# One half of the batch after the other in a pairwise bilinear kernel: more product buffers, sums six halves late, every second add by DMA, a GpSimd chunk in every second half

## The chip, the cores and the metric

The kernel runs on one core of a Trainium2 chip. The metric is the device time of one launch in microseconds (us), the median of the runs shown. Engines carry the names of the profile: PE (TensorE), DVE (VectorE), ACT (ScalarE), POOL (GpSimd), SP (SyncE, which only issues transfers here).

## The reference

The input is r_x [2048, 32, 64] (batch, fields, embedding) and a kernel [64, 496, 64], both float32. For each of the 496 pairs of fields (r < c) and each batch row one number comes out:

```
row, col = np.triu_indices(num_fields, k=1)
p = x[:, row]
q = x[:, col]
out = jnp.einsum('bni,oni,bno->bn', p, kernel, q)
```

So for a pair, x[r] goes through a 64x64 matrix, the result is multiplied element by element with x[c], and the 64 products are summed.

## The kernel before

The embedding lies on the partitions and two fields stand on top of each other (128 partitions = 2 fields x 64), so x is 16 tiles "x 0" to "x 15". The work is 68 **jobs**, in an order written out by hand. A **quad** job (g, k), of which there are 56, takes the two fields of tile k as movers and the four fields of group g: eight pairs. There are eight **pair** jobs and four **diag** jobs for the pairs that are left. Each job is done for two **halves** of the batch (b = 0, 1, 1024 rows each), which gives 136 halves of jobs; the text calls one of these "a half". `HALVES` before is job by job, both b of a job one after the other.

A half consists of **chunks** of 512 batch rows: four for a quad (two h, two c), two for a pair or a diag, 496 in all. For each chunk:

- PE makes t = W x in PSUM, in one of `TBUF` = 3 buffers `tps`, by eight matmuls (each shows as two records, so 16 records a chunk). It waits until the chunk three earlier was multiplied.
- DVE multiplies t with the fields of the other side (`mult`, or an x tile for a pair) and writes the products to SBUF: `prod0` for h = 0, `prod1` for h = 1 (L352).
- For a quad, POOL then adds prod1 to prod0 (L237, one instruction of 128x2048). `prod0` has `H0BUF` = 4 buffers of a half each, `prod1` has `H1BUF` = 3. PE waits for the add three quads earlier before the first h = 1 chunk.
- PE sums the products over the partitions with a matmul by ones into `rps` (L305, again 16 records), `SUM_LAG` = 3 halves after the half's own chunks. The text calls 16 records, whether a chunk or a sum, one **unit** of PE: there are 496 + 136 = 632.

Sixteen halves share one accumulation in `rps`. ACT then copies its two rows to `sums` and stores them, one after the other (L210, L212); this is all that ACT does. All loads are issued by SP in program order. x tiles are loaded whole (14 places for 16 tiles, two are reloaded), weights once a job into `WBUF` = 8 places, the multipliers into two places, one set of 2 MiB at a time. Ahead of the first chunk PE does `WARM` = 16 small matmuls (L314).

Of the kernel before, what the change touches and what calls it, by code (L numbers as in the profile page):

```python
# [6 lines left out]
BATCH = 2048  # L7
FIELDS = 32
E = 64
# [4 lines left out]
XSLOTS = XT - 2  # L14
GROUPS = FIELDS // 4
TBUF = 3
H0BUF = 4
H1BUF = 3
WBUF = 8
PLACES = 16  # L20
SUM_LAG = 3
SCRATCH = 4096
WARM = 16
# [6 lines left out]
DIAG = [(14, 15, 0, 1), (2, 3, 4, 5), (6, 7, 8, 9), (10, 11, 12, 13)]  # L30


def quads(g, first, end):
    return [("quad", g, k) for k in range(first, end)]


JOBS = (quads(7, 0, 2) + [("pair", 7)] + quads(7, 2, 4) + [("diag", 0)] + quads(7, 4, 9) + [("pair", 6)]
        + quads(7, 9, 14) + [("pair", 5)] + quads(6, 0, 6) + [("pair", 4)] + quads(6, 6, 12)
        + [("diag", 1)] + quads(5, 0, 6) + [("pair", 3)] + quads(5, 6, 10) + [("diag", 2)] + quads(4, 0, 6)
        + [("pair", 2)] + quads(4, 6, 8) + quads(3, 0, 4) + [("diag", 3)] + quads(3, 4, 6) + quads(2, 0, 4)  # L40
        + [("pair", 1)] + quads(1, 0, 2) + [("pair", 0)])
NJ = len(JOBS)
HALVES = [(n, b) for n in range(NJ) for b in range(2)]
GROUPS_OF_SUMS = -(-len(HALVES) // PLACES)
# [6 lines left out]
MULTIPLIERS = [("quad", 7, 0), ("diag", 0, 1), ("quad", 6, 1), ("diag", 1, 0), ("quad", 5, 1), ("diag", 2, 0),  # L51
               ("quad", 4, 1), ("quad", 3, 0), ("diag", 3, 1), ("quad", 2, 1), ("quad", 1, 0)]


def chunks_of(job):
    return QUAD_CHUNKS if job[0] == "quad" else PLAIN_CHUNKS


def chunks_before(m):
    return sum(len(chunks_of(JOBS[n])) for n, _ in HALVES[:m])  # L60


def quads_before(m):
    return sum(JOBS[n][0] == "quad" for n, _ in HALVES[:m])


def x_slot(k):
    return k if k < XSLOTS else k - 2
# [8 lines left out]
def multiplier_of(job):  # L77
    return next(i for i, (kind, n, _) in enumerate(MULTIPLIERS) if (kind, n) == job[:2])


def last_half_of(multiplier):
    return max(m for m, (n, _) in enumerate(HALVES)
               if JOBS[n][0] != "pair" and multiplier_of(JOBS[n]) == multiplier)


def nth_in_slot(multiplier, b):

    return sum(slot == MULTIPLIERS[multiplier][2] and (i, b) != (0, 0)
               for i, (_, _, slot) in enumerate(MULTIPLIERS[:multiplier + 1]))


def build(nc, x, xm, w, out):
# [4 lines left out]
    with ctx:  # L97
# [6 lines left out]
        xs = sb("xs", [128, XSLOTS, BATCH])  # L104
        mult = sb("mult", [128, 2, 2, BATCH])
        weights = sb("weights", [128, WBUF, 256])

        prod0 = sb("prod0", [128, H0BUF, 2, 2, CH])
        prod1 = sb("prod1", [128, H1BUF, 2, 2, CH])
# [6 lines left out]
        x_loaded = [[sem(f"x_{k}_half_{b}_loaded") for b in range(2)] for k in range(XT)]  # L116
        mult_loaded = [[sem(f"multipliers_{s}_half_{b}_loaded") for b in range(2)] for s in range(2)]
# [6 lines left out]
        prod_ready = sem("prod_ready")  # L124
        added = sem("added")
        half_summed = sem("half_summed")
        sums_copied = sem("sums_copied")
        sums_stored = [sem(f"sums_{s}_stored") for s in range(2)]
# [3 lines left out]
        @block.sync  # L132
        def _(sp):
            def load_weights(n):
                slot = n % WBUF
                if n >= WBUF:

                    sp.wait_ge(t_ready, chunks_before(2 * (n - WBUF) + 2))
                width = 256 if JOBS[n][0] == "quad" else 128
                sp.dma_start(weights[:, slot, 0:width], w[n, :, 0:width]).then_inc(weights_loaded[slot], 16)  # L140

            def load_x(k, b):
                part = slice(b * HB, (b + 1) * HB)
                sp.dma_start(xs[:, x_slot(k), part], x[k, :, part]).then_inc(x_loaded[k][b], 16)  # L144

            def load_multiplier(i, b):
                part = slice(b * HB, (b + 1) * HB)
                slot = MULTIPLIERS[i][2]
                sp.dma_start(mult[:, slot, :, part], xm[i, :, :, part]).then_inc(mult_loaded[slot][b], 16)

            def reload_multiplier(i):

                before = max(p for p in range(i) if MULTIPLIERS[p][2] == MULTIPLIERS[i][2])
                sp.wait_ge(prod_ready, chunks_before(last_half_of(before) + 1))
                for b in range(2):
                    load_multiplier(i, b)

            load_weights(0)

            for h, c in QUAD_CHUNKS:  # L160
                part = slice(c * CH, c * CH + CH)
                if h == 0:
                    sp.dma_start(xs[:, x_slot(0), part], x[0, :, part]).then_inc(first_x_loaded[c], 16)  # L163
                sp.dma_start(mult[:, 0, h, part], xm[0, :, h, part]).then_inc(first_mult_loaded[h][c], 16)  # L164
            load_x(0, 1)
            load_multiplier(0, 1)
            load_weights(1)
            load_x(1, 0)
            load_x(1, 1)
            for n in range(2, 5):  # L170
                load_weights(n)
            for k in (14, 15, 2, 3):
                for b in range(2):
                    load_x(k, b)
            for n in range(5, WBUF):
                load_weights(n)
            for i in range(2):
                load_multiplier(1, i)
            for k in range(4, 6):
                for b in range(2):  # L180
                    load_x(k, b)
            for k in range(6, XSLOTS):
                if k >= XT - 4 and x_slot(k + 2) == k:

                    sp.wait_ge(prod_ready, chunks_before(2 * JOBS.index(("pair", 7)) + 2))
                    sp.wait_ge(t_ready, chunks_before(2 * JOBS.index(("diag", 0)) + 2))
                for b in range(2):
                    load_x(k, b)
            due = {}
            for i in range(2, len(MULTIPLIERS)):  # L190
                before = max(p for p in range(i) if MULTIPLIERS[p][2] == MULTIPLIERS[i][2])
                due[i] = HALVES[last_half_of(before)][0]
            todo = sorted(due)
            for n in range(WBUF, NJ):
                load_weights(n)
                while todo and due[todo[0]] <= n - WBUF:
                    reload_multiplier(todo.pop(0))
            for i in todo:
                reload_multiplier(i)

        @block.scalar
        def _(act):
            def store(group):

                act.wait_ge(half_summed, min(PLACES * (group + 1), len(HALVES)))
                for row in range(2):
                    if group:

                        act.wait_ge(sums_stored[row], 16 * group)
                    nc.scalar.activation(sums[:, row, :], rps[:, row, :], ACT.Copy).then_inc(sums_copied, 1)  # L210
                    act.wait_ge(sums_copied, 2 * group + row + 1)
                    act.dma_start(out[group, row], sums[:, row, :]).then_inc(sums_stored[row], 16)  # L212

            for group in range(GROUPS_OF_SUMS):
                store(group)
            for row in range(2):
                act.wait_ge(sums_stored[row], 16 * GROUPS_OF_SUMS)

        @block.gpsimd
        def _(pool):  # L220
# [10 lines left out]
            for m, (n, b) in enumerate(HALVES):  # L231
                if JOBS[n][0] == "quad":

                    pool.wait_ge(prod_ready, chunks_before(m) + 4)
                    into = prod0[:, m % H0BUF].rearrange("p c a n -> p (c a n)")
                    other = prod1[:, quads_before(m) % H1BUF].rearrange("p c a n -> p (c a n)")
                    nc.gpsimd.tensor_tensor(into, into, other, ALU.add).then_inc(added, 1)  # L237

        @block.tensor
        def _(pe):  # L240
            def x_part(row, k, b, c):
                at = b * HB + c * CH
                return xs[E * row:E * row + E, x_slot(k), at:at + CH]


            def full_chunk(slot, k, h, b, c, buf):

                for row in range(2):
                    for q in range(4):
# [3 lines left out]
                                                x_part(row, k, b, c), start=True, stop=True)  # L253
                return last

            def diag_chunk(slot, j, b, c, buf):
                for row in range(2):
                    for q in range(4):
                        last = nc.tensor.matmul(tps[32 * q:32 * q + 32, buf, row, :],  # L259
                                                weights[E * row:E * row + E, slot, 32 * q:32 * q + 32],  # L260
                                                x_part(row, DIAG[j][2 * row + q // 2], b, c), start=True, stop=True)
                return last

            def half(m):
                n, b = HALVES[m]
# [52 lines left out]
            for m in range(len(HALVES)):  # L318
                half(m)
                if m >= SUM_LAG:  # L320
                    sum_half(m - SUM_LAG)
# [100 lines left out]
```

## Time and profile before

| | us |
|---|---|
| runs shown | 586.16, 586.76, 585.68; median 586.16 |
| the profiled execution's own time | 586.17 |
| its span, first to last instruction | 584.4 |
| PE busy / DVE busy / POOL busy / ACT busy | 571.9 / 562.9 / 510.9 / 12.1 |

The span is what the trace shows; about 1.8 us of the time lie outside it. PE's busy time is modelled from its pipelined matmuls and says little on how full it is; how long PE takes for a unit when nothing holds it is read from a stretch where no engine holds it.

### The profile page before, as it was taken

What the parts mean: (1) busy time and instruction counts of PE and PEld (TensorE: products, weight loads), DVE (VectorE), ACT (ScalarE), POOL (GpSimd) and SP (SyncE); (2) the same over time, 40 slices, a digit from 0 to 9 for tenths busy, and PEclk for the clock granted to TensorE, in tenths of its full rate; (3) what the DMA queues carried; (4) which work ended last, traced back from release to release, by engine and by line L of the source; (5) the groups of instructions that cost most, each with busy time, mean ns of one, the idle gap of its engine ahead of it and who ended that gap; (6) DMA issues with size and microseconds to landing.
All of it is one profiled execution on the core that took longest, in us unless ns stands there. A gap on an engine that the chain in (4) does not pass through costs nothing.

```text
span 584.4 us, 21350 instructions
## 1 busy us (share of the span) xinstructions
PE 571.9 (98%) x10144; PEld 179.1 (31%) x10144; DVE 562.9 (96%) x496; ACT 12.1 (2%) x19; POOL 510.9 (87%) x123
## 2 busy tenths in 40 slices
PE   7999999999999999999999999999999999999996
PEld 3233323333323332332222332322233223332332
DVE  3999999999999999998999999899999999999995
ACT  0000000000000000000000000000000000000000
POOL 2867999699699969997899889689988998799975
PEclk9999999999999999999999999999999999999999
DMA  8999701000500001005400001530010402440011
GB/s 295 399 408 343 274 29 34 20 18 13 194 22 12 21 17 56 11 20 174 177 19 16 21 11 56 191 132 11 20 52 13 163 20 56 151 150 2 2 38 38
DMA packets 23510, 54.06 MB, mean 93 GB/s; under 512 B 2304, under 2 KB 11008, under 8 KB 23424
## 3 DMA queue, kind: packets, MB, share of 16 engines
q1 hardware_dynamic: 20832, 47.98, 23.3%
q10 hardware_dynamic: 2592, 4.72, 2.2%
q8 instruction: 80, 1.31, 1.0%
q14 instruction: 6, 0.05, 0.0%
HBM read 47.97 MB, written 4.72 MB: 90 GB/s over the span
## 4 chain that ended last, share of the span: by engine, by line
PE 74%; DVE 17%; DMA 4%; POOL 2%; POOLq 1%; ACT 1%; SPq 1%; issue 0%; ACTq 0%; DVEq 0%
PE tps L251 57%; DVE prod L352 17%; PE rps L305 16%; DMA mult<-x_multipliers 4%; POOL prod L237 2%; PE tps L259 1%; POOLq L97 1%; ACT sums L210 1%; SPq L164 0%; ACTq L212 0%; SPq L163 0%; SPq L144 0%; SPq L140 0%; DVEq L350 0%
## 5 line engine op out<-in xcount | busy, mean ns | idle before, releaser
L237 POOL TENSOR_TENSOR prod<-prod 128x2048 f32<-128x2048 f32 x112 | 510.0, 4609 | 65.6 <-DVE prod L352 65.6
L352 DVE TENSOR_TENSOR prod<-tps,mult 128x1024 f32<-128x1024 f32 x464 | 526.3, 1225 | 14.2 <-PE tps L251 8.3
L251 PE MATMUL tps<-xs,weights 64*32 64x512 f32 x7680 | 463.3, 592 | 5.4 <-DVE prod L352 3.3
L251 PEld LDWEIGHTS tps<-xs,weights 64*32 64x32 f32 x7680 | 128.1, 106 | 313.8 <-DVE prod L352 218.7
L305 PE MATMUL rps<-prod,ones_quad 64*32 64x512 f32 x1792 | 119.8, 589 | 1.1 <-POOL prod L237 1.0
L305 PEld LDWEIGHTS rps<-prod,ones_quad 64*32 64x32 f32 x1792 | 35.0, 107 | 63.0 <-issue 59.1
L352 DVE TENSOR_TENSOR prod<-tps,xs 128x1024 f32<-128x1024 f32 x32 | 37.4, 1227 | 0.0
L305 PE MATMUL rps<-prod,ones_pair 64*32 64x512 f32 x384 | 25.4, 589 | 0.0
L210 ACT ACTIVATE sums<-rps 128x512 f32<-128x512 f32 x18 | 10.8, 600 | 569.1 <-PE rps L305 565.3
L259 PE MATMUL tps<-xs,weights 64*32 64x512 f32 x256 | 15.4, 589 | 0.0
L305 PEld LDWEIGHTS rps<-prod,ones_pair 64*32 64x32 f32 x384 | 7.6, 107 | 13.0 <-issue 13.0
L259 PEld LDWEIGHTS tps<-xs,weights 64*32 64x32 f32 x256 | 5.1, 106 | 8.6 <-issue 6.1
L314 PE MATMUL rps<-ones_quad 128*32 128x62 f32 x32 | 3.5, 311 | 1.8 <-POOL ones_pair L228 1.8
L314 PEld LDWEIGHTS rps<-ones_quad 128*32 128x32 f32 x32 | 3.3, 175 | 1.8 <-POOL ones_pair L228 1.8
L210 ACT ACT_TABLE_LOAD x1 | 1.3, 1283 | 0.7 <-PEq L407 0.7
L226 POOL MEMSET ones_quad<- 32x1 f32 x4 | 0.4, 92 | 0.2
L221 POOL MEMSET ones_quad<- 128x62 f32 x1 | 0.2, 152 | 0.3 <-POOLq L407 0.3
L407 POOL MEMSET const-float32-0.0<- 128x1 f32 x1 | 0.1, 104 | 0.2 <-issue 0.2
L228 POOL MEMSET ones_pair<- 128x1 f32 x1 | 0.1, 104 | 0.1
L222 POOL MEMSET ones_pair<- 128x62 f32 x1 | 0.2, 151 | 0.0
L407 POOL MEMSET const-bfloat16-1.0<- 128x1 bf16 x1 | 0.1, 107 | 0.0
L407 POOL MEMSET const-uint8-127<- 128x1 uint8 x1 | 0.1, 107 | 0.0
(1 smaller groups left out, 0.1 us busy)
## 6 DMA issues: line engine op xcount, KB each, us to landing
mult<-x_multipliers SPq DMA_DIRECT2D x21, 1024.0 KB, 8.2
xs<-x_t SPq DMA_DIRECT2D x31, 512.0 KB, 13.7
weights<-w_t SPq DMA_DIRECT2D x56, 128.0 KB, 2.7
sums_t<-sums ACTq DMA_DIRECT2D x18, 256.0 KB, 2.0
mult<-x_multipliers SPq DMA_DIRECT2D x4, 256.0 KB, 5.1
weights<-w_t SPq DMA_DIRECT2D x12, 64.0 KB, 1.8
xs<-x_t SPq DMA_DIRECT2D x2, 256.0 KB, 4.4
```

Of the source, the lines that this page charges most:

```text
L97: with ctx:
L210: nc.scalar.activation(sums[:, row, :], rps[:, row, :], ACT.Copy).then_inc(sums_copied, 1)
L221: nc.gpsimd.memset(ones_quad[:, :], 0.0).then_inc(ones_zeroed, 1)
L222: nc.gpsimd.memset(ones_pair[:, :], 0.0).then_inc(ones_zeroed, 1)
L226: nc.gpsimd.memset(ones_quad[32 * q:32 * q + 32, 30 + q % 2:31 + q % 2], 1.0).then_inc(ones_ready, 1)
L237: nc.gpsimd.tensor_tensor(into, into, other, ALU.add).then_inc(added, 1)
L251: last = nc.tensor.matmul(tps[32 * q:32 * q + 32, buf, row, :], weights[E * row:E * row + E, slot, at:at + 32], x_part(row, k, b, c), star ...
L259: last = nc.tensor.matmul(tps[32 * q:32 * q + 32, buf, row, :], weights[E * row:E * row + E, slot, 32 * q:32 * q + 32], x_part(row, DIAG[j ...
L305: last = nc.tensor.matmul(rps[32 * q:32 * q + 32, row, :], ones[E * row:E * row + E, 30 - 2 * place:62 - 2 * place], prod0[E * row:E * row ...
L314: nc.tensor.matmul(rps[0:32, 1, 0:62], ones_quad[:, 0:32], ones_quad[:, :], start=True, stop=True)
L352: nc.vector.tensor_tensor(into, tps[:, i % TBUF], multiplier(job, h, b, c), ALU.mult).then_inc(prod_ready, 1)
L407: nc = bacc.Bacc("TRN2", target_bir_lowering=False, num_devices=1, dynamic_dma_scratch_size=SCRATCH)
```

## The change

The half of the batch becomes the outer loop: all 68 jobs for b = 0, then all for b = 1. The order of jobs comes from a rule (`jobs_in_order`), with the pairs and diags spread evenly among the quads. The x tiles are only 1024 wide (16 places, each reloaded once for b = 1), the multipliers are three places of 1 MiB, and weights are loaded once a half: 136 weight loads in place of 68. SP issues the loads in an order sorted by when the place is free and by when it is needed (`LEAD` = 8 halves ahead).

`prod0` has 9 buffers and `prod1` 5. The sum of a half is issued `SUM_LAG` = 6 halves later, less towards the end. Of the 112 quad halves (counted n = 0 to 111), those with n odd from 9 on have their add done by a DMA that accumulates SBUF into SBUF, issued on POOL's queue (52 of them). Those with n even from 4 on have their chunk (h, c) = (0, 0) copied from PSUM by ACT and multiplied by POOL in SBUF instead of by DVE (54 of them). POOL keeps 60 adds. The last store's second row is copied by DVE and stored by SP. The 16 small matmuls are gone, and the DMA scratch is 8192 in place of 4096.

```diff
-H0BUF = 4
-H1BUF = 3
+P0BUF = 9
+P1BUF = 5
 WBUF = 8
+MBUF = 3
-SUM_LAG = 3
-SCRATCH = 4096
-WARM = 16
+SUM_LAG = 6
+LEAD = 8
+SCRATCH = 8192
...
-HALVES = [(n, b) for n in range(NJ) for b in range(2)]
+HALVES = [(job, b) for b in range(2) for job in jobs_in_order(b)]
...
+DMA_ADDS = {m for n, m in enumerate(QUADS) if n >= 8 and n % 2 == 1}
+GPSIMD_MULTIPLIES = {m for n, m in enumerate(QUADS) if n >= 4 and n % 2 == 0}
+
+def by_gpsimd(m, h, c):
+    return (h, c) == (0, 0) and m in GPSIMD_MULTIPLIES
...
+def lag_of(m):
+    return min(SUM_LAG, max(1, (NH - 1 - m) // 2 + 1))
...
+                    if by_gpsimd(m, h, c):
+                        act.wait_ge(t_ready, i + 1)
+                        nc.scalar.activation(prod0[:, m % P0BUF, c], tps[:, i % TBUF], ACT.Copy).then_inc(taken, 1)
...
+                        pool.wait_ge(taken, gpsimd_before(i + 1))
+                        nc.gpsimd.tensor_tensor(into[:, c], into[:, c], multiplier(m, h, c),
+                                                ALU.mult).then_inc(multiplied, 1)
...
+                    if m in DMA_ADDS:
+                        pool.dma_start(total, other, accum_op=ALU.add).then_inc(dma_added[buf], 16)
+                    else:
+                        nc.gpsimd.tensor_tensor(total, total, other, ALU.add).then_inc(added, 1)
...
-                    if (h, c) == (1, 0) and quads_before(m) >= H1BUF:
-
-                        pe.wait_ge(added, quads_before(m) - H1BUF + 1)
+                    if (h, c) == (1, 0) and quads_before(m) >= P1BUF:
+
+                        wait_for_add(QUADS[quads_before(m) - P1BUF])
...
-            for _ in range(WARM):
-                nc.tensor.matmul(rps[0:32, 1, 0:62], ones_quad[:, 0:32], ones_quad[:, :], start=True, stop=True)
...
+            dve.wait_ge(half_summed, NH)
+            dve.wait_ge(sums_stored[1], 16 * (GROUPS_OF_SUMS - 1))
+            nc.vector.tensor_copy(sums[:, 1, :], rps[:, 1, :]).then_inc(sums_copied[1], 1)
```

On POOL, before, from its set-up of the ones to its end (prod is prod0 or prod1):

```order
L226 MEMSET ones_quad 32x1 x4
L228 MEMSET ones_pair 128x1
L237 ISA
L237 TENSOR_TENSOR prod<-prod 128x2048 x112
L97 UNCONDITIONAL_BRANCH
```

And on POOL after the change, from the same place on:

```order
L347 TENSOR_TENSOR prod<-prod 128x2048 x4
L333 TENSOR_TENSOR prod<-prod,mult 128x1024
L347 TENSOR_TENSOR prod<-prod 128x2048 x2
L333 TENSOR_TENSOR prod<-prod,mult 128x1024
L347 TENSOR_TENSOR prod<-prod 128x2048 x2
L333 TENSOR_TENSOR prod<-prod,mult 128x1024
L347 TENSOR_TENSOR prod<-prod 128x2048
L345 DMA prod<-prod 128x2048
L333 TENSOR_TENSOR prod<-prod,mult 128x1024
L347 TENSOR_TENSOR prod<-prod 128x2048
L345 DMA prod<-prod 128x2048
```

From the ninth quad half on, POOL's queue repeats multiply, add, DMA issue for every two quad halves.

On PE, before, the last rows of its queue (tps rows are chunks of 8 instructions each, rps rows are sums):

```order
L251 MATMUL tps<-xs,weights 32x512 x32
L305 MATMUL rps<-prod,ones_quad 32x512 x8
L251 MATMUL tps<-xs,weights 32x512 x16
L305 MATMUL rps<-prod,ones_quad 32x512 x8
L251 MATMUL tps<-xs,weights 32x512 x16
L305 MATMUL rps<-prod,ones_quad 32x512 x16
L305 MATMUL rps<-prod,ones_pair 32x512 x16
```

And after the change:

```order
L360 MATMUL tps<-xs,weights 32x512 x32
L427 MATMUL rps<-prod,ones_quad 32x512 x16
L360 MATMUL tps<-xs,weights 32x512 x16
L427 MATMUL rps<-prod,ones_quad 32x512 x16
L360 MATMUL tps<-xs,weights 32x512 x16
L427 MATMUL rps<-prod,ones_quad 32x512 x8
L427 MATMUL rps<-prod,ones_pair 32x512 x16
```

The last quad half is the x32 row; its sum, behind a DMA add now, is the x8 row behind the last chunks, with only the two pairs' sums after it. At its other end PE's queue now starts with 26 chunks before the first sum, where it was 16 (`L360 MATMUL tps<-xs,weights 32x512 x208` against `L251 MATMUL tps<-xs,weights 32x512 x128`).

## Rows read from the trace of the kernel before

**Rows 1.** The page: busy time of the engines; DMA queues with packets, MB, share.

```profile
PE 571.9 (98%) x10144; PEld 179.1 (31%) x10144; DVE 562.9 (96%) x496; ACT 12.1 (2%) x19; POOL 510.9 (87%) x123
q1 hardware_dynamic: 20832, 47.98, 23.3%
q10 hardware_dynamic: 2592, 4.72, 2.2%
```

**Rows 2.** Waits: engine line, waited for, us in total, times, longest.

```profile
PEld tps L251 <- DVE prod L352: 218.7, 378, 2.1
POOL prod L237 <- DVE prod L352: 65.6, 13, 10.2
DVE prod L352 <- PE tps L251: 8.3, 4, 7.1
DVE prod L352 <- DMA mult<-x_multipliers: 5.0, 3, 1.8
```

**Rows 3.** Timeline of quad halves: start, length, engine, line, operation.

```profile
298.85 13.67 DVE L352 TENSOR_TENSOR prod<-tps,mult 128x1024 f32<-128x1024 f32 x12
300.74 3.88 PE L251 MATMUL tps<-xs,weights 64*32 64x512 f32 x64
...
303.52 0.18 PEld L251 LDWEIGHTS tps<-xs,weights 64*32 64x32 f32 x16 [0.91 <-DVE prod L352]
...
305.27 3.88 PE L251 MATMUL tps<-xs,weights 64*32 64x512 f32 x64
```

**Rows 4.** Timeline of pair halves.

```profile
207.31 1.07 PE L305 MATMUL rps<-prod,ones_quad 64*32 64x512 f32 x16
208.17 1.93 PE L251 MATMUL tps<-xs,weights 64*32 64x512 f32 x32
...
209.89 1.07 PE L305 MATMUL rps<-prod,ones_quad 64*32 64x512 f32 x16
```

**Rows 5.** Timeline of a quad half behind pair halves.

```profile
30.79 3.64 PE L251 MATMUL tps<-xs,weights 64*32 64x512 f32 x64
31.96 13.67 DVE L352 TENSOR_TENSOR prod<-tps,mult 128x1024 f32<-128x1024 f32 x12
...
33.24 0.28 PEld L251 LDWEIGHTS tps<-xs,weights 64*32 64x32 f32 x16 [0.57 <-DVE prod L352]
```

**Rows 6.** Timeline of the start.

```profile
5.54 4.04 PE L251 MATMUL tps<-xs,weights 64*32 64x512 f32 x64 [0.25 <-DMA xs<-x_t]
...
7.15 4.62 DVE L352 TENSOR_TENSOR prod<-tps,mult 128x1024 f32<-128x1024 f32 x4 [7.15 <-PE tps L251]
...
11.00 2.81 PE L251 MATMUL tps<-xs,weights 64*32 64x512 f32 x48 [1.42 <-DMA xs<-x_t]
...
13.57 13.67 DVE L352 TENSOR_TENSOR prod<-tps,mult 128x1024 f32<-128x1024 f32 x12 [1.80 <-DMA mult<-x_multipliers]
```

**Rows 7.** Busy time by windows: PE, PEld, DVE, ACT, POOL, then clock, DMA share, GB/s.

```profile
0.00:10.00 10.00, 7.55 (x96) 4.28 (x96) 2.85 (x3) 1.28 (x1) 0.92 (x11) 1.00 0.76 239
10.00:20.00 10.00, 7.75 (x128) 1.77 (x128) 8.20 (x8) 0.00 (x0) 6.29 (x2) 1.00 1.04 408
```

**Rows 8.** Groups of page part 5, and DMA issues of part 6.

```profile
L210 ACT ACTIVATE sums<-rps 128x512 f32<-128x512 f32 x18 | 10.8, 600 | 569.1 <-PE rps L305 565.3
...
sums_t<-sums ACTq DMA_DIRECT2D x18, 256.0 KB, 2.0
```

**Rows 9.** Timeline of POOL near the end: four adds on end.

```profile
559.08 18.23 POOL L237 TENSOR_TENSOR prod<-prod 128x2048 f32<-128x2048 f32 x4 [4.60 <-DVE prod L352]
```

**Rows 10.** Timeline: SP's issue of two multiplier loads, one weights load, and DVE behind.

```profile
268.92 1.55 SPq L149 DMA_DIRECT2D mult<-x_multipliers  x2
...
271.89 0.34 SPq L140 DMA_DIRECT2D weights<-w_t  x1
...
275.10 1.23 DVE L352 TENSOR_TENSOR prod<-tps,mult 128x1024 f32<-128x1024 f32 x1 [1.63 <-DMA mult<-x_multipliers]
```

**Rows 11.** Timeline of the end.

```profile
578.24 1.93 PE L305 MATMUL rps<-prod,ones_pair 64*32 64x512 f32 x32
...
580.27 0.60 ACT L210 ACTIVATE sums<-rps 128x512 f32<-128x512 f32 x1 [20.91 <-PE rps L305]
...
581.29 0.60 ACT L210 ACTIVATE sums<-rps 128x512 f32<-128x512 f32 x1 [0.42 <-ACT sums L210]
581.91 0.34 ACTq L212 DMA_DIRECT2D sums_t<-sums  x1
```

More of the change, by code:

```diff
@@ new lines, with jobs_in_order @@
+LEAD = 8
+SCRATCH = 8192
+DIAG = [(12, 13, 14, 15), (8, 9, 10, 11), (4, 5, 6, 7), (0, 1, 2, 3)]
+PLAIN = [("pair", 7), ("diag", 0), ("pair", 6), ("diag", 1), ("pair", 5), ("pair", 4), ("diag", 2), ("pair", 3),
+         ("pair", 2), ("diag", 3), ("pair", 1), ("pair", 0)]
+def jobs_in_order(b):
+    quads = [("quad", g, k) for g in range(FIELDS // 4 - 1, 0, -1)
+             for k in (range(2 * g) if b == 0 else range(2 * g - 1, -1, -1))]
+    spread = len(PLAIN) if b == 0 else len(PLAIN) - 1
+    out = []
+    for n, job in enumerate(quads, 1):
+        out.append(job)
+        out += [PLAIN[i] for i in range(len(PLAIN)) if min((i + 1) * len(quads) // spread, len(quads)) == n]
+    return out
@@ L55, in chunks_of @@
-def chunks_of(job):
-    return QUAD_CHUNKS if job[0] == "quad" else PLAIN_CHUNKS
+def chunks_of(m):
+    return QUAD_CHUNKS if HALVES[m][0][0] == "quad" else PLAIN_CHUNKS
+CHUNKS = [(m, h, c) for m in range(NH) for h, c in chunks_of(m)]
+QUADS = [m for m in range(NH) if HALVES[m][0][0] == "quad"]
 def chunks_before(m):
-    return sum(len(chunks_of(JOBS[n])) for n, _ in HALVES[:m])
+    return sum(len(chunks_of(p)) for p in range(m))
 def quads_before(m):
-    return sum(JOBS[n][0] == "quad" for n, _ in HALVES[:m])
@@ L67, in x_slot, with gpsimd_before, dve_before, gpsimd_adds_before @@
-def x_slot(k):
-    return k if k < XSLOTS else k - 2
+    return sum(q < m for q in QUADS)
+DMA_ADDS = {m for n, m in enumerate(QUADS) if n >= 8 and n % 2 == 1}
+GPSIMD_MULTIPLIES = {m for n, m in enumerate(QUADS) if n >= 4 and n % 2 == 0}
+def by_gpsimd(m, h, c):
+    return (h, c) == (0, 0) and m in GPSIMD_MULTIPLIES
+def gpsimd_before(i):
+    return sum(by_gpsimd(*chunk) for chunk in CHUNKS[:i])
+def dve_before(i):
+    return i - gpsimd_before(i)
+def gpsimd_adds_before(m):
+    return sum(q < m and q not in DMA_ADDS for q in QUADS)
@@ L71, in movers_of, with dma_adds_before @@
+def dma_adds_before(m, buf):
+    return sum(q < m and q in DMA_ADDS and n % P1BUF == buf for n, q in enumerate(QUADS))
 def movers_of(job):
@@ L74, in movers_of, with multiplier_of, halves_with_multiplier, halves_with_mover @@
     return (job[2] if job[0] == "quad" else 2 * job[1],)
[L77 to L89, printed above, removed]
+MULTIPLIERS = []
+for job, b in HALVES:
+    if job[0] != "pair" and job[:2] + (b,) not in MULTIPLIERS:
+        MULTIPLIERS.append(job[:2] + (b,))
+def multiplier_of(m):
+    job, b = HALVES[m]
+    return MULTIPLIERS.index(job[:2] + (b,))
+def halves_with_multiplier(i):
+    return [m for m in range(NH) if HALVES[m][0][0] != "pair" and multiplier_of(m) == i]
+def halves_with_mover(k, b):
+    return [m for m in range(NH) if HALVES[m][1] == b and k in movers_of(HALVES[m][0])]
+def half_with_pair_multiplier(k, b):
+    return HALVES.index((("pair", k // 2), b)) if k % 2 else None
+def loads_in_order():
+    out = []
+    for m in range(1, NH):
+        out.append((m - WBUF, m, ("weights", m)))
+    for k in range(XT):
+        for b in range(2):
+            if (k, b) == (0, 0):
+                continue
+            users = halves_with_mover(k, b) + ([half_with_pair_multiplier(k, b)] if k % 2 else [])
+            free = -1
+            if b:
+                free = max(halves_with_mover(k, 0) + ([half_with_pair_multiplier(k, 0)] if k % 2 else []))
+            out.append((max(free, min(users) - LEAD), min(users), ("x", k, b)))
+    for i in range(1, len(MULTIPLIERS)):
+        free = halves_with_multiplier(i - MBUF)[-1] if i >= MBUF else -1
+        need = halves_with_multiplier(i)[0]
+        out.append((max(free, need - LEAD), need, ("multiplier", i)))
+    return [what for _, _, what in sorted(out)]
+def lag_of(m):
+    return min(SUM_LAG, max(1, (NH - 1 - m) // 2 + 1))
 def build(nc, x, xm, w, out):
@@ L146, in load_multiplier, with wait_for_products @@
[L146 to L156, printed above, removed]
+            def wait_for_products(m):
+                end = chunks_before(m + 1)
+                sp.wait_ge(prod_ready, dve_before(end))
+                if gpsimd_before(end):
+                    sp.wait_ge(multiplied, gpsimd_before(end))
@@ L162, in _ @@
                 if h == 0:
-                    sp.dma_start(xs[:, x_slot(0), part], x[0, :, part]).then_inc(first_x_loaded[c], 16)
+                    sp.dma_start(xs[:, 0, part], x[0, :, part]).then_inc(first_x_loaded[c], 16)
                 sp.dma_start(mult[:, 0, h, part], xm[0, :, h, part]).then_inc(first_mult_loaded[h][c], 16)
[L165 to L199, printed above, removed]
+            for what in loads_in_order():
+                if what[0] == "weights":
+                    load_weights(what[1])
+                elif what[0] == "x":
+                    load_x(what[1], what[2])
+                else:
+                    load_multiplier(what[1])
+            sp.wait_ge(sums_copied[1], GROUPS_OF_SUMS)
+            sp.dma_start(out[GROUPS_OF_SUMS - 1, 1], sums[:, 1, :]).then_inc(sums_stored[1], 16)
+            sp.wait_ge(sums_stored[1], 16 * GROUPS_OF_SUMS)
         @block.scalar
@@ L369 @@
     xt = xf.reshape(XT, 2 * E, BATCH)
-    xm = np.zeros((len(MULTIPLIERS), 2 * E, 2, BATCH), x.dtype)
-    for i, (kind, n, _) in enumerate(MULTIPLIERS):
+    first = [p[:2] for p in MULTIPLIERS if p[2] == 0]
+    xm = np.zeros((len(first), 2 * E, 2, BATCH), x.dtype)
+    for i, (kind, n) in enumerate(first):
         if kind == "quad":
```

234 lines of the change are left out of this document (140 added, 94 removed).

## Prediction

> **What bounds the kernel now.** The page's busy line comes first [rows 1]: PE 98%, DVE 96%, POOL 87%. Three full engines; the waits tell which one the others wait for. PE's weight loads waited for DVE 378 times, 218.7 us together, and POOL waited 65.6 us for DVE, while DVE waited for anyone a handful of times [rows 2]. So in most of the span DVE is the engine the others stand behind. The timeline of quad halves shows the rate [rows 3]: DVE does 12 chunks in 13.67 us; with the last one's own 1.225 us taken off, that is 12.44 / 11 = 1.131 us a chunk. PE's four chunks of a quad half start at 300.74 and again at 305.27: 4.53 us a half, which is 4 x 1.131. PE's loads sit 0.91 us before DVE frees a buffer.
>
> How fast is PE when DVE doesn't hold it? A pair half has two chunks (2.26 us of DVE) and three units of PE, and there its sums start at 207.31 and 209.89 [rows 4]: 2.58 us, or 0.858 us a unit. So a quad half is 4.53 us by DVE and 5 x 0.858 = 4.29 us by PE, a pair or diag half 2.26 against 2.58. POOL's add is 18.23 / 4 = 4.56 us on end [rows 9], which is also more than 4.29: POOL would be the next wall at once. Check: 112 x 4.53 + 24 x 2.58 = 569 us, and start, end and the multiplier waits make up the other 15 of 584.4.
>
> **What the change does, part by part.**
>
> *DVE.* 54 chunks go: 442 are left, and a copy. A pair of quad halves costs DVE 7 x 1.131 = 7.92 us, PE 8.58. DVE is no longer the wall.
>
> *Does PE reach 0.858 with only three PSUM buffers?* PE may start a chunk when the one three earlier is free. In one row it did that behind pair halves [rows 5]: four chunks in 3.64 us (3 x 0.858 plus the last one's 1.07), though its weight load waited to 33.24 for DVE. DVE had started that chunk's predecessor at 31.96, 1.17 us after PE at 30.79, and freed it 1.28 us later: 2.45 us, where three units are 2.57. The margin is 0.12 us. Inside a half of four DVE chunks DVE falls back 0.27 us a chunk, 0.82 us by the last, but then a sum lies between (3.43 us for three chunks and a sum), so 2.45 + 0.82 = 3.27 still fits; the next half has one chunk less and clears it. I take no loss here.
>
> *ACT's copy of 128x1024* is not in the trace. ACT's 128x512 copy takes 0.60 us [rows 8]; the bounds are 0.60 and twice that, 1.20, and I take 1.05. Even 1.20 gives 1.17 + 1.20 + 0.05 = 2.42 us, under 2.57. But the stores sit in ACT's queue: a store waits for a sum, then takes two copies and two issues, about 2.05 us from the sum's end (580.27 to 581.29 between the copies [rows 11]). Where the next half has an ACT chunk (three of the eight stores inside the run) the chunk three later comes about 0.8 us late: 2.4 us.
>
> *POOL.* For two quad halves: an add 4.56, a multiply of half the width, and a DMA issue D. The multiply isn't in the trace: bounds 2.28 (half the add, since the add has the same two inputs) and 4.56; I take 2.29, as it moves half the elements. 6.85 + D against 8.58 leaves 1.73 us for D. The nearest rows are SP's issues, 0.34 us for a small and 1.55 / 2 = 0.78 for a 1 MiB one behind another [rows 10]; the far end is the 4.56 us of the add that it replaces. Software on POOL writes it, for two reads and a write, so I take 1.0, and it is hidden. What is behind it in POOL's queue is the next multiply and add. Both are needed only 5 quad halves later, when PE reuses prod1: PE must wait there from about 13 us of lag on. Halves 4 to 7, with two adds and a multiply per two, lag 2 x (11.4 - 8.6) = 5.7 us, covered.
>
> *The DMA add* is not in the trace either. The load queue moved 47.98 MB in 23.3% of 584.4 us [rows 1], 2.84 us a MB on all 16 engines, 2.98 a MiB. The add reads 2 MiB and writes 1. Bounds: one stream, 2.98; three, 8.93. It is nearest to two, the reads, as a copy's write goes along with its read: 5.95 us. Beside it a store of 256 KB lands in 2.0 us [rows 8], of which 0.75 is moving: 1.25 fixed, so 7.2 us from issue to landing. Latency is no matter inside the run (needed some 16 us after its issue). Load: 52 x 5.95 = 309 us; loads grow by 8.3 MB of weights to 56.3 MB, 160 us; stores 13. Together 482 of 565: 85%. The Trainium skill ("Collectives: The Full Stack", "The bandwidth ceiling") has a reducing DMA limited by its two source reads at half a copy's rate, some 16 GB/s for each engine's output. By that figure, as an estimate, the add would take 4.1 us, the tail below would shrink by 1.8 us, and the sum with it; no row here shows it.
>
> *Loads.* The multiplier waits (5.0 us [rows 2]) go: a set has at least 5 halves between its place falling free and its use, 21 us against 6.2 us for two 1 MiB loads (268.92 to 275.10 [rows 10]). x tiles have 8 halves. *Start.* Before, half 1's products began at 13.57, for lack of multipliers [rows 6]; now half 1 is a new x tile, behind 2.5 MiB: 3.0 MB with itself. 239 GB/s over the first 10 us and 408 after [rows 7] bring it at 11.5, or 12.5 with what is issued behind it; plus one unit and the handover that is 13.6 again. I keep 13.57.
>
> *The small matmuls gone.* PE's first chunk, at 5.54 [rows 6], ran at 1.00 of full clock by the profile, 2.4 GHz [rows 7]. If the four chunks of half 0 ran at the lower level, 1.2 GHz, they would take 4 x 1.72 and end at 12.6; DVE would finish them near 13.8, behind a cover of 13.57. Bounds 0 and 1.2 us, I take 0. The Trainium skill ("TensorE: Matmul & The Clock Gate", Part 1) says the array's clock starts at half and is released by activity. By that rule the whole 1.2 us would be added; by the row, nothing.
>
> **The sum.** DVE has done half 3 at 13.57 + 12 x 1.131 = 27.1. No sums are due until half 6 is through, so PE could only wait for DVE: nine more DVE chunks (one of ten is POOL's) end at 37.3; chunk 25 goes in three chunks before, at 33.9, and ends at 34.8. From there 632 - 26 = 606 units x 0.858 = 520: 554.8. Stores 2.4: 557.2. *Tail*: count from the start of quad half 110. Half 111 starts at 6 units = 5.15, its products are ready at 5.15 + 2.57 + 1.07 + 0.9 + 1.2 = 10.9, the DMA add is issued by 11.9 and lands at 19.1. PE has other work for 18 units = 15.4, then waits 3.7: 560.9. After the last unit's end (0.2) came 4.2 us to 584.4, with two copies in a row [rows 11]; DVE's copy beside ACT's saves 1.0. Span 564.3. The profiled execution lay 1.77 outside its span (586.17 against 584.4) and equals the median: **566 us**, 3.4% faster.
>
> **Rivals.**
> - *DMA engines become the wall* (the other side). From the first DMA add, about 50 us in, 139 us of loads and stores remain. At 8.93 us an add: 50 + 464 + 139 + 7 = 660 us. It decides from 52 x T = 584 - 50 - 139 - 7 on, T = 7.5 us. For it: the engines are 85% taken by my value, and x reloads crowd at the change of b. Against: a copy already reads and writes at once.
> - *POOL becomes the wall*: D over 1.73. With 2.5 it is 52 x 0.77 = 40 us, less 13 of lag that the buffers take: 27 more, 593 us. It turns slower than before at D = 2.4. For it: no POOL issue in the trace; against: SP's 0.34 to 0.78.
> - *The handover eats the gain*: the margin of 0.12 us fails and PE loses 0.1 to 0.2 us a quad half, 11 to 22 us: 577 to 588. For it: the weight loads wait at nearly every chunk [rows 2]; against: rows 5, where a wait cost nothing.
>
> **Chances.** PE-bound as summed 0.60, own range 559 to 573; handover 0.13; DMA wall 0.14; POOL wall 0.13, the last two partly mild (between 573 and 585). By 0.2%, about what a measurement can tell here: faster 0.77, same 0.03, slower 0.20. The range takes in a mild POOL or DMA wall: 558 to 592.
>
> **What would show it.** Right: sums of quad halves 4.29 us apart for long stretches, DVE idle 7 to 8%, PE's waits short; ACT copies near 1.05 us; POOL idle before some adds; one PE wait of 3 to 4 us at the end. Wrong: POOL busy without a gap and PE waiting for adds means D; DMA share near 1 and PE waiting for DMA adds or weights means T; quad halves of 4.4 to 4.5 us with PE waiting for DVE or ACT means the handover.

## The result

The changed kernel takes 576.47 us (median of four runs, 575.64 to 578.12) against 586.37 us for the kernel before beside it: a ratio of 0.9835, 95% interval 0.9814 to 0.9856. That is 1.7% faster; 3.4% and 566 us were forecast. The time lies inside the forecast range (558 to 592), but the gain is half of what was forecast.

The page of the changed kernel, its busy line and DMA queues (q0 is new: the adds that POOL issues):

```profile
PE 553.8 (96%) x10112; PEld 230.5 (40%) x10112; DVE 509.8 (89%) x443; ACT 66.8 (12%) x72; POOL 452.2 (79%) x177
q0 software_dynamic: 7488, 54.53, 48.0%
q1 hardware_dynamic: 30768, 56.37, 29.4%
q10 hardware_dynamic: 2448, 4.46, 2.1%
q8 instruction: 80, 1.31, 0.9%
```

Against [rows 1], DVE fell from 96% of the span to 89%, POOL from 87 to 79, and the span is 574.3 us. Its groups carry the durations that the prediction had only bounds for:

```profile
L347 POOL TENSOR_TENSOR prod<-prod 128x2048 f32<-128x2048 f32 x60 | 275.7, 4598 | 43.8 <-DVE prod L461 42.5
L333 POOL TENSOR_TENSOR prod<-prod,mult 128x1024 f32<-128x1024 f32 x54 | 138.9, 2573 | 29.4 <-ACT prod L301 29.3
L301 ACT ACTIVATE prod<-tps 128x1024 f32<-128x1024 f32 x54 | 55.4, 1025 | 440.7 <-PE tps L360 440.7
L345 POOL DMA_DIRECT2D prod<-prod x52 | 45.8, 881 | 35.2 <-DVE prod L461 28.6
...
prod<-prod POOLq DMA_DIRECT2D x52, 1024.0 KB, 9.0
```

The issue on POOL takes 0.88 us, ACT's copy 1.03, POOL's multiply 2.57, and an add lands 9.0 us after the start of its issue (medians). The timeline of two quad halves answers [rows 3]:

```profile
200.27 3.67 PE L360 MATMUL tps<-xs,weights 64*32 64x512 f32 x64
...
202.74 0.29 PEld L360 LDWEIGHTS tps<-xs,weights 64*32 64x32 f32 x16 [0.56 <-DVE prod L461]
...
204.56 3.67 PE L360 MATMUL tps<-xs,weights 64*32 64x512 f32 x64
...
208.85 3.67 PE L360 MATMUL tps<-xs,weights 64*32 64x512 f32 x64
```

The chunks of a quad half start every 4.29 us (200.27, 204.56, 208.85), where it was 4.53, and four of them last 3.67 us although a weight load still waits for DVE. Between 200 and 250 us PE's units lie 0.858 us apart, with less than 0.05 us lost in all. So the body of the kernel does just what was forecast. What is missing is in PE's waits:

```profile
PE tps L360 <- DMA xs<-x_t: 5.5, 1, 5.5
PE tps L360 <- issue: 3.0, 3, 1.9
PE rps L427 <- issue: 2.8, 3, 1.8
PE rps L427 <- DMA prod<-prod: 2.6, 1, 2.6
PE tps L360 <- ACT prod L301: 2.1, 3, 0.9
```

"issue" is a wait that no event of the profile explains. To place them, the starts of PE's records were taken 16 by 16, a unit each, and 0.858 us subtracted from each distance. From the first sum (unit 26, at 36.12 us) to the last unit (569.32) the 605 distances hold 14.1 us more than 605 x 0.858:

| at (us) | lost (us) | where |
|---|---|---|
| 81.6, 84.4, 88.7, 507.3, 536.7 | 0.86 + 0.25 + 0.84 + 0.68 + 1.37 = 4.0 | in the middle of units or with no wait of their own; the 0.25 at 84.4 is a wait for DVE, which had fallen behind in the stop before |
| 102.1, 295.5, 489.4 | 1.26 + 0.86 + 0.91 = 3.0 | chunk three behind an ACT chunk, in halves 22, 70, 118 |
| 553.6 | 2.1 | sum of half 128, the first of the last group of sums |
| 166.8 | 0.3 | sum of half 32, first of its group |
| 567.6 | 2.8 | sum of half 133, behind the last DMA add |
| elsewhere | 1.9 | up to 0.3 at a time |

The 2.1 us at 553.6 lie behind two copies of a store on ACT:

```profile
551.92 0.60 ACT L291 ACTIVATE sums<-rps 128x512 f32<-128x512 f32 x1 [2.41 <-PE rps L427]
...
552.93 0.60 ACT L291 ACTIVATE sums<-rps 128x512 f32<-128x512 f32 x1 [0.41 <-ACT sums L291]
...
553.63 1.09 PE L427 MATMUL rps<-prod,ones_quad 64*32 64x512 f32 x16 [1.78 <-issue]
```

The second copy ends at 553.53 and PE's sum starts 0.1 us later.

One of the stops without a wait, in the timeline (a sum of 16 records):

```profile
505.73 1.06 PE L427 MATMUL rps<-prod,ones_quad 64*32 64x512 f32 x13
...
507.14 0.62 PE L427 MATMUL rps<-prod,ones_quad 64*32 64x512 f32 x2 [0.35 <-issue]
507.14 0.14 PEld L427 LDWEIGHTS rps<-prod,ones_quad 64*32 64x32 f32 x2 [1.25 <-issue]
```

Thirteen records run, then nothing is issued until 507.14. The program has no semaphore inside those 16 records, so no semaphore of the program holds PE there. The instruction queue (q8) fetched a packet of 16 KB at 504.9; 2.2 us later PE went on. At 78.8, 86.3 and 533.9 fetches start 2.3 to 2.7 us ahead of the restart in the same way.

The places of the stops say more. Counted in PE's matmul records from 0, PE goes on at records 1233, 1359, 9069 and 9575. The 80 packets of q8 for 10112 records are one packet every 126.4 records, and the four places lie 126, 7710 and 506 records apart: 1, 61 and 4 packets. So PE stops where one packet ends and the next has not come. With this one can count, for each fetch, how many records PE still has in hand when the fetch starts. Before the four stops it is 15 to 30. Before every other fetch it is 41 or more, and there PE does not stop. Half of the fetches start with 82 records in hand or fewer; in the kernel before it was 141, never under 74.

### The profile page after: what moved, and what is told of

It reads as the page before. It is cut to its first block, busy times and chain, and to the rows that moved or that the text cites. A ratio compares the mean times of both kernels' runs of the same rounds, so it can differ in the third digit from the quotient of the medians.

```text
span 574.3 us, 21552 instructions
## 1 busy us (share of the span) xinstructions
PE 553.8 (96%) x10112; PEld 230.5 (40%) x10112; DVE 509.8 (89%) x443; ACT 66.8 (12%) x72; POOL 452.2 (79%) x177
## 4 chain that ended last, share of the span: by engine, by line
PE 93%; DMA 2%; issue 2%; ACT 1%; POOL 1%; DVE 1%; ACTq 0%; SPq 0%; POOLq 0%; DVEq 0%
PE tps L360 71%; PE rps L427 20%; PE tps L368 2%; DMA prod<-prod 1%; POOL prod L347 1%; DMA xs<-x_t 1%; ACT sums L291 1%; DVE prod L461 1%; ACT prod L301 1%; ACTq L293 0%; DVE sums L466 0%; SPq L244 0%; POOLq L165 0%; DVEq L459 0%
## 5 line engine op out<-in xcount | busy, mean ns | idle before, releaser
L461 DVE TENSOR_TENSOR prod<-tps,mult 128x1024 f32<-128x1024 f32 x410 | 472.3, 1217 | 55.9 <-PE tps L360 54.5
L360 PE MATMUL tps<-xs,weights 64*32 64x512 f32 x7680 | 454.8, 592 | 11.2 <-DMA xs<-x_t 5.5
L347 POOL TENSOR_TENSOR prod<-prod 128x2048 f32<-128x2048 f32 x60 | 275.7, 4598 | 43.8 <-DVE prod L461 42.5
L360 PEld LDWEIGHTS tps<-xs,weights 64*32 64x32 f32 x7680 | 172.5, 106 | 259.2 <-issue 124.4
L333 POOL TENSOR_TENSOR prod<-prod,mult 128x1024 f32<-128x1024 f32 x54 | 138.9, 2573 | 29.4 <-ACT prod L301 29.3
L427 PE MATMUL rps<-prod,ones_quad 64*32 64x512 f32 x1792 | 128.2, 589 | 5.4 <-issue 2.8
L301 ACT ACTIVATE prod<-tps 128x1024 f32<-128x1024 f32 x54 | 55.4, 1025 | 440.7 <-PE tps L360 440.7
L345 POOL DMA_DIRECT2D prod<-prod x52 | 45.8, 881 | 35.2 <-DVE prod L461 28.6
L427 PEld LDWEIGHTS rps<-prod,ones_quad 64*32 64x32 f32 x1792 | 43.5, 107 | 61.0 <-issue 50.1
L368 PE MATMUL tps<-xs,weights 64*32 64x512 f32 x256 | 15.9, 589 | 0.0
L427 PEld LDWEIGHTS rps<-prod,ones_pair 64*32 64x32 f32 x384 | 9.2, 107 | 11.4 <-issue 8.4
L368 PEld LDWEIGHTS tps<-xs,weights 64*32 64x32 f32 x256 | 6.3, 107 | 7.4 <-issue 4.0
```

Of the source, the lines that this page charges most:

```text
L301: nc.scalar.activation(prod0[:, m % P0BUF, c], tps[:, i % TBUF], ACT.Copy).then_inc(taken, 1)
L333: nc.gpsimd.tensor_tensor(into[:, c], into[:, c], multiplier(m, h, c), ALU.mult).then_inc(multiplied, 1)
L345: pool.dma_start(total, other, accum_op=ALU.add).then_inc(dma_added[buf], 16)
L347: nc.gpsimd.tensor_tensor(total, total, other, ALU.add).then_inc(added, 1)
L427: last = nc.tensor.matmul(rps[32 * q:32 * q + 32, row, :], ones[E * row:E * row + E, 30 - 2 * place:62 - 2 * place], prod0[E * row:E * row ...
L461: nc.vector.tensor_tensor(into, tps[:, i % TBUF], multiplier(m, h, c), ALU.mult).then_inc(prod_ready, 1)
```

## The experiments

The kernel before ran beside each of them; ratios are to it, and 0.9835 is the changed kernel's.

**Short DMA adds.**

```diff
-                        pool.dma_start(total, other, accum_op=ALU.add)
+                        pool.dma_start(total[:, 0:256], other[:, 0:256], accum_op=ALU.add)
```

> The changed kernel with each DMA add moving 256 of its 2048 columns (the other 1792 columns of those sums are left out); issue, waits and order stay. Theory A, that PE's 4 to 5 us of stops in the middle of a unit, without a semaphore, come from instruction fetches kept waiting behind the 8 KB packets of the DMA adds: these stops go, and with the wait at the tail (2.8 us) the span falls by 7 to 8 us, to about 567. Theory B, that the stops come from somewhere else (code layout, PE's queue): they stay, only the tail wait goes, span about 571.5.

Measured: 568.54 us, ratio 0.9676 (0.966 to 0.9693), span 568.7. PE's waits:

```profile
PE tps L360 <- DMA xs<-x_t: 10.1, 2, 5.5
PE tps L360 <- ACT prod L301: 1.9, 3, 0.7
PE rps L427 <- issue: 1.8, 1, 1.8
```

All five stops are gone and so is the wait for the last add; the 0.9 us stops behind ACT and the 2.0 us at half 128 stay (that is the "issue" of 1.8 that is left). Half of the fetches now start with 122 records in hand or fewer, never under 61. So the stops come from the DMA adds, and theory B (code layout, PE's queue) is out. What of the adds makes a fetch late is not shown by this run: the packets became shorter and the adds' share of the DMA engines fell too, from 48.0 to 8.1%. The time fell by 8 us although the profiled execution lost 3 us more at its start.

**The sum of half 128 later.**

```diff
 def lag_of(m):
+    if m == PLACES * (GROUPS_OF_SUMS - 1):
+        return 5
     return min(SUM_LAG, max(1, (NH - 1 - m) // 2 + 1))
```

> The changed kernel with the sum of half 128, the first of the last group of sums, behind half 133 instead of directly behind the sum that ends the group before. Theory: the 2.1 us in which PE stands at 553.6 is the wait for the two copies of the store, and goes; span 2 to 3 us shorter, about 571.5. Rival: it is a late instruction fetch like the other stops, which stays about where it is: no change beyond 0.5 us.

Measured: 572.43 us, ratio 0.9754 (0.9737 to 0.977). The stop before that sum is gone from the trace, so it was the wait for the two copies of the store. The time fell by 4.0 us (4.7 by the ratios), more than 3; in this execution the stops at 81.6 to 88.7 are missing too, which this edit doesn't touch. Its first sum starts at 37.4 us and not at 36.1, so PE meets the transfers at another moment; that this is the reason is not shown.

**No DMA adds.**

```diff
-DMA_ADDS = {m for n, m in enumerate(QUADS) if n >= 8 and n % 2 == 1}
+DMA_ADDS = set()
```

> The changed kernel with all 112 adds on POOL, GpSimd chunks kept. POOL then has two adds of 4.57 and a multiply of about 2.4 for every two quad halves, 11.5 us against PE's 8.58: POOL becomes the wall, 54 x 11.5 plus the first four adds, the waits at pairs filled by its lag: 635 to 650 us. If the DMA adds bought nothing: 576.

Measured: 668.87 us, ratio 1.1394 (1.137 to 1.1418). POOL became the wall, and the time is 19 us above the expected range:

```profile
PE 577.6 (87%) x10112; PEld 212.0 (32%) x10112; DVE 514.9 (77%) x443; ACT 66.7 (10%) x72; POOL 637.5 (96%) x177
...
PE tps L360 <- POOL prod L347: 57.2, 29, 2.5
```

Its 510.0 us of adds and 129.0 of multiplies are 639 us, as the expectation had it, with no gap from 20 us to 660. What the expectation left out is the time around them: POOL's first adds wait for the first products, and some 7 us come after the last.

**No GpSimd chunks.**

```diff
-GPSIMD_MULTIPLIES = {m for n, m in enumerate(QUADS) if n >= 4 and n % 2 == 0}
+GPSIMD_MULTIPLIES = set()
```

> The changed kernel with all 496 chunks on DVE, DMA adds kept. If DVE was the wall before and the chunks moved to POOL are what opens it: quad halves 4.52 us apart again, 112 x 0.23 = 26 us more than the changed kernel, less the stops of PE that then lie under DVE's time: 590 to 600 us, no faster than the kernel before. If the deeper buffers and the later sums brought the gain: near 576.

Measured: 588.18 us, ratio 1.003 (1.0018 to 1.0042). That is 2 us under the expected 590 to 600, and the first theory holds. DVE is the wall again, at 563.1 us of busy time for 497 instructions, and POOL waits for it:

```profile
PE 569.3 (97%) x10112; PEld 186.2 (32%) x10112; DVE 563.1 (96%) x497; ACT 11.4 (2%) x18; POOL 321.4 (55%) x123
...
PEld tps L360 <- DVE prod L461: 189.7, 336, 0.9
```

Everything else of the change together buys nothing by itself: the 54 chunks taken from DVE are what pays, and the DMA adds are what makes room on POOL for them.

**The small matmuls back.**

```diff
             pe.wait_ge(ones_ready, 5)
+            for _ in range(16):
+                nc.tensor.matmul(rps[0:32, 1, 0:62], ones_quad[:, 0:32], ones_quad[:, :], start=True, stop=True)
```

> The changed kernel with the 16 small matmuls of before back at its front. In the changed kernel's trace PE's first three units take 1.68, 1.71 and 1.54 us where 0.858 is usual. Theory: with the matmuls back they take 0.86 each, but half 1 waits for its x tile until 13.3 anyway, so the start of half 1 and the time do not move: within 1 us of the changed kernel (576.5). Rival: the slow start is on the path, 1.5 to 2.5 us faster.

Measured: 581.48 us (578.38 to 584.68), ratio 0.9911 (0.9879 to 0.9944): 5 us slower, which neither side expected. In the trace the first units of half 0 take 1.07, 0.86 and 0.86 us, but then PE waits 3.4 us for the x tile and starts half 1 at 1.66 and 1.71 us a unit. The granted clock falls to its lower level behind that wait: it reads 0.50 from 12.5 to 15.8 us. The stops lie at other places now (0.71 us near 360, 0.2 to 0.4 near 408, 416, 456 and 461). The whole loss of this execution is at its end: the last DMA add lands 9.2 us after the start of its issue, where it was 6.9, so the wait before the sum of half 133 is 5.0 us where it was 2.8, and the two units behind it take 1.71 us each, at a granted clock of 0.50. Why the add landed later, and where the slower executions lose 3 us more, is open.

**x tiles ahead of the weights.**

```diff
-    return [what for _, _, what in sorted(out)]
+    out = [what for _, _, what in sorted(out)]
+    first = [("weights", 1), ("x", 1, 0), ("weights", 2), ("x", 2, 0)]
+    return first + [what for what in out if what not in first]
```

> The changed kernel with SP's loads in the order weights 1, x 1, weights 2, x 2, then the others as they were: half 1's x tile no longer stands behind five weight loads (0.7 MB, 1.7 us at 408 GB/s). Theory: PE's wait for x at the start (5.5 us in the changed kernel, 8.6 and 10.1 us over two waits in later profiles) falls by 1.7 to 4 us, and the time by as much: 572 to 575. Rival: DVE's first four halves set the start whatever the tile: no change.

Measured: 571.72 us (570.37 to 575.65), ratio 0.9757 (0.973 to 0.9785). The median is close to where the theory put it, but the profiled execution is the slowest of the six, and it doesn't show the gain: half 1 starts at 12.96 us against 13.34, and the first sum at 36.12 in both. There PE is the one that is late, at twice its usual unit time until 13.3 us, and DVE waits for it:

```profile
7.83 8.62 PE L362 MATMUL tps<-xs,weights 64*32 64x512 f32 x104 [0.77 <-DMA xs<-x_t]
...
9.97 1.23 DVE L463 TENSOR_TENSOR prod<-tps,mult 128x1024 f32<-128x1024 f32 x1 [1.51 <-PE tps L362]
...
11.68 1.22 DVE L463 TENSOR_TENSOR prod<-tps,mult 128x1024 f32<-128x1024 f32 x1 [0.48 <-PE tps L362]
```

So at the start two things hide each other, the tile and PE's slow units. How much the order of loads is worth alone this trace doesn't settle; the last two runs below say more.

**No GpSimd chunk behind a store.**

```diff
+BEHIND_A_STORE = {22, 70, 118}
-GPSIMD_MULTIPLIES = {m for n, m in enumerate(QUADS) if n >= 4 and n % 2 == 0}
+GPSIMD_MULTIPLIES = {m for n, m in enumerate(QUADS) if n >= 4 and n % 2 == 0 and m not in BEHIND_A_STORE}
```

> The changed kernel without the GpSimd chunk in the three halves 22, 70 and 118, which come right behind a store (DVE multiplies those chunks). Theory: the three stops of 0.9 to 1.3 us in which PE waited for ACT's copy, because ACT was still at the store, go; DVE is then a little behind in these halves, 0.3 us each: 2 to 2.5 us faster, 574. Rival: DVE's fourth chunk in three halves in a row costs PE as much: no change.

Measured: 572.86 us, ratio 0.976 (0.9742 to 0.9778). The three stops behind ACT are gone, and 0.2 us twice or so are left in each of their places. The theory holds; the gain of 3.6 us is above its 2.5, with fewer of the fetch stops in this execution too (only the one near 536 is left).

**Sums three halves late.**

```diff
-SUM_LAG = 6
+SUM_LAG = 3
```

> The changed kernel with sums three halves late (SUM_LAG 3) instead of six, buffers as they are. A DMA add is issued about 5.8 us after its half's start plus up to 1, and lands 9.0 us later (median) at about 15.7; the sum three halves later is due at 3 x 4.29 + 3.4 = 16.3, earlier where a pair half lies between (14.6). Theory A: PE waits about 1 us where a pair or diag half lies between or the DMA queue is crowded, some 20 to 30 times: 590 to 605 us. Theory B, that lateness was never the limit: 576 within 2 us.

Measured: 634.61 us, ratio 1.0834 (1.0805 to 1.0862): theory A, but dearer than its 590 to 605. PE waited longer at a time, and its clock fell:

```profile
PE rps L427 <- DMA prod<-prod: 44.5, 19, 4.6
...
92.25 1.09 PE L427 MATMUL rps<-prod,ones_quad 64*32 64x512 f32 x16 [3.41 <-DMA prod<-prod]
93.13 5.34 PE L360 MATMUL tps<-xs,weights 64*32 64x512 f32 x64
```

After 3.4 us of waiting a half's chunks took 5.34 us instead of 3.67, and from 93.4 to 96.7 us the granted clock is 0.50. Its mean over the run is 0.969 (0.999 in the changed kernel).

**DMA adds in rows of 4 KB.** Both product buffers get 4 free elements behind each 1024 columns, and the DMA takes the two parts as a dimension of its own:

```diff
-        prod0 = sb("prod0", [128, P0BUF, 2, 2, CH])
-        prod1 = sb("prod1", [128, P1BUF, 2, 2, CH])
+        prod0 = sb("prod0", [128, P0BUF, 2, 2 * CH + 4])
+        prod1 = sb("prod1", [128, P1BUF, 2, 2 * CH + 4])
...
-                    total = into.rearrange("p c a n -> p (c a n)")
+                    total = prod0[:, m % P0BUF, :, 0:2 * CH]
```

> The changed kernel with 16 bytes left free between the two 1024-column parts of each product buffer, so that a DMA add moves rows of 4 KB where it moved 8 KB: same bytes, same number of DMAs, twice the packets of half the length. Theory A (PE's stops come from instruction fetches behind long packets of the add): the stops shrink to half or less, 2 to 4 us faster. Theory B (they come from the total load of the DMA engines): stops stay, same time. The issue on POOL may grow from 0.88 to up to 1.7 us, which its slack of 1.7 still covers.

Measured: 578.26 us (575.26 to 579.08), ratio 0.9836 (0.9812 to 0.986): no faster.

```profile
q0 software_dynamic: 14144, 54.53, 52.4%
...
L347 POOL DMA_DIRECT2D prod<-prod x52 | 62.7, 1205 | 33.8 <-DVE prod L463 27.2
...
PE rps L429 <- DMA prod<-prod: 3.6, 1, 3.6
```

In the trace the stops at 81.6, 84.4, 88.7 and 507.3 are gone and the one at 536.7 is 0.55 us instead of 1.37. That looks like theory A, but it does not decide. With rows of 8 KB the stops at 81.6 to 88.7 are missing as well where the first sum starts at another time than 36.1 us (the sum of half 128 later, no chunk behind a store), and the one at 507.3 is missing in two runs. And the fetches are no earlier: half of them start with 77 records in hand or fewer, against 82 with rows of 8 KB, while the adds' share of the engines rose from 48.0 to 52.4%. Whether the length of the packets or the load makes the fetches late stays open.

The adds land later (9.8 us), the tail waits 3.9 us, and the units after it run slow (0.4, 0.9 and 0.4 us lost, at a granted clock of 0.51). Those 2.8 us in the tail pay back most of the 3.5. The profiled execution is the fastest of five, at a mean granted clock of 0.996; the three that took over 578 us have 0.991 to 0.993, so they probably ran more units at the lower level, which is not seen.

**The changed kernel again.** Nothing edited.

> The changed kernel as it is, beside the others on the same chip: 576.5 within 2 us, and in its trace again stops of PE inside a unit, 3 to 6 us together.

Measured: 576.53 us, ratio 0.982 (0.98 to 0.984). Its stops without a wait lie at 81.8, 84.6, 88.6, 506.9 and 536.2 and make 3.9 us: they belong to the program, not to the moment. What differs from the first execution is the end: behind the same 2.8 us of waiting the last three units lose 1.7 us more, at a granted clock of 0.50 (1.00 in the first).

**The edits together.** The sum of half 128, the store, the order of loads, and the small matmuls:

> Four edits of the earlier runs together: the sum of half 128 later, no GpSimd chunk right behind a store, x 1 and x 2 ahead of the weights, and the 16 small matmuls back. By the runs so far: half 128's sum 3 us, the store 2.5, and at the start the small matmuls and the tile order each take away what hides the other (PE at twice its unit time, and the wait for x), 2 to 3 us together: 567 to 569. Rival: the small matmuls cost 4 us whatever stands beside them, as they did alone (581.5 against 576.5): 572 to 574.

Measured: 569.97 us, ratio 0.9713 (0.9696 to 0.9729), a little above the expected 567 to 569. And the same without the small matmuls:

> The same without the small matmuls. If they only help where the x tile is early: 1.5 to 2.5 us slower than with them, about 570. If they cost time by themselves: 3 to 4 us faster than with them.

Measured: 566.72 us (565.26 to 570.31), ratio 0.9668 (0.9641 to 0.9694), the fastest of all. The small matmuls cost 3.3 us here. They do not pay at the start: with them the first units of half 0 still took 1.71 and 0.99 us, and the first sum starts at 33.5 us with them and at 33.6 without, both 2.5 us before the changed kernel's. Of the edits only the order of loads can have moved it in the run without small matmuls. The gain shows here and not in the run that had it alone because that one ran at twice the usual unit time until 13.3 us, these no longer than to 9. The stops come out nearly even: with the small matmuls 0.98 us at 355.5 and 1.84 at 432.6, without them 0.7 at 500.6 and 1.4 at 530. That 32 more records shift where the fetches fall fits both runs with small matmuls but was not tried by itself. Most of the difference, 2.4 us, is at the end: the last add lands after 7.7 us against 6.9, and only with the small matmuls do the units behind the wait take 1.71 us, at a granted clock of 0.50. So that the small matmuls themselves cause the loss is not shown. PE's waits in the fastest kernel:

```profile
PE tps L365 <- DMA xs<-x_t: 4.8, 1, 4.8
PE rps L432 <- DMA prod<-prod: 1.7, 1, 1.7
PE tps L365 <- issue: 0.7, 1, 0.7
PE rps L432 <- issue: 0.3, 1, 0.3
```

## Why the prediction was wrong in size

The mechanism was right. DVE was the wall, POOL the next, and with both relieved PE sets the rate at 0.858 us a unit. The step "Does PE reach 0.858 with only three PSUM buffers?", on a margin of 0.12 us, came out so. None of the three rivals took place: POOL waits (79% busy), the DMA engines stand at 80% in sum (85% was forecast), and the handover costs nothing.

Of the terms with bounds only:
- Issue on POOL: taken 1.0, measured 0.88. Hidden, as said.
- ACT's copy: 1.05, measured 1.03. Three ACT stops: 2.4 us forecast, 3.0 measured.
- POOL's multiply: 2.29, measured 2.57 (2.4 alone, 2.7 directly behind a DMA issue). Still inside the room.
- Engine time of a DMA add: taken 5.95 us; measured 48.0% of 574.3 us for 52 adds, 5.3 us. The Trainium skill's figure of half a copy's rate ("Collectives: The Full Stack", "The bandwidth ceiling") had given 4.1 as an estimate; the measurement lies between the two, with 12.4 GB/s for each engine's output where half of the Trainium skill's 31 makes some 16, an estimate. Landing: 7.2 forecast from the end of the issue, 8.1 measured so (9.0 from its start), beside the other traffic.
- Tail: 3.7 forecast, 2.8 measured. The last add landed 6.1 us after the end of its issue. Here the prediction was lucky: in the same program run again the units behind the wait lost 1.7 us more.

What failed is the step "From there 632 - 26 = 606 units x 0.858 = 520: 554.8. Stores 2.4". It allowed the run of units no loss but the three ACT stops. The gap of 10.0 us between the forecast span (564.3) and the measured one (574.3) is made of:

| term | forecast | measured | difference |
|---|---|---|---|
| first sum starts | 34.8 | 36.1 | 1.3 |
| PE's stops for late instruction fetches (with the 0.25 behind the first) | 0 | 4.0 | 4.0 |
| sum of half 128 behind the store's copies, and half 32 | 0 | 2.4 | 2.4 |
| ACT stops | 2.4 | 3.0 | 0.6 |
| small losses, up to 0.3 each | 0 | 1.9 | 1.9 |
| tail wait | 3.7 | 2.8 | -0.9 |
| from the last unit to the end | 3.4 | 4.1 | 0.7 |

The fetches: the DMA load was weighed only against the adds and the loads, as "85% taken"; that PE's own instructions come through the same engines was left out. The short adds took those stops away. The sum of half 128: the shrinking lag puts it directly behind the sum that ends the group before, so there are no chunks left to cover two copies in a row (1.0 us from one to the next [rows 11]). This stood in the code and in the rows, and was not followed.

*Start.* The prediction took the small matmuls' removal at nothing, for two reasons: the row that reads 1.00 of full clock, and the cover of the x tile. The first was a misreading. The first three units took 1.68, 1.71 and 1.54 us, twice 0.858, while the clock column reads 1.00 there. The trace's clock records begin only at 10.23 us, the moment from which the units are fast, and at 6.27 us in the kernel before, whose first unit took 1.23 us: where there is no record the column reads 1.00. By the Trainium skill ("TensorE: Matmul & The Clock Gate", Part 1) the array starts at half its clock; the durations of the units agree with that. The second reason held, since PE then waited for the tile in any case; the tile came 0.8 us later than forecast (13.34 against 12.5), most of the 1.3.

## What to carry to other kernels

When a change makes PE the wall, every small stop of PE that lay under another engine before becomes time: look for the places where a buffer group changes hands and where a shared engine does a store, and keep a few units of other work between them. A transfer that is hidden can still cost by what shares the DMA engines with it, instruction fetches too; leave a term for it when the engines' share goes from a quarter to four fifths. And take an offload together with what makes room for it: here the moved chunks alone give 668.9 us and the DMA adds alone 588.2, both together 576.5. Last, read an execution's end before you believe a difference of 2 us: a wait of some 3 us can drop TensorE's clock or not, and one add can land 2 us later.

## What the runs showed of the hardware

- 52 accumulating DMAs of 1 MiB from SBUF into SBUF, in rows of 8 KB: 0.88 us on POOL to issue, 5.3 us of 16 engines each, 9.0 us to landing. In rows of 4 KB: 1.21, 5.8 and 9.8.
- PE's instructions come in packets of 16 KB by the DMA engines, one for every 126.4 matmul records here. With the engines 80% busy, 48% of it by the adds, PE ran out of them four times in 574 us, for 0.7 to 1.4 us each, always at the border of a packet and at the same places in two executions of the same program. It happened where the fetch started with 30 records or fewer in hand; with 41 or more it did not. With adds of 128 KB in rows of 1 KB there was no such stop. The kernel before had its DMA engines full from 14 to 64 us with rows of 4 KB and less and no such stop, but there DVE held PE, and no fetch started with fewer than 74 records in hand.
- After 3.4 us of waiting a half's chunks took 5.34 us instead of 3.67, at a granted clock of 0.50. After 2.8 us of waiting at the end, the same program ran on at 1.00 in one execution and at 0.50 in another.
- The clock column reads 1.00 at the start of a trace where units take twice their usual time; the first record of the clock comes only where the units get fast (10.23 us in the changed kernel, 13.34 with the x tiles ahead of the weights).
